# A state-space phase on one core: two of five products on GpSimd, one scan over all sequences of a unit, and a preparation on TensorE and ScalarE

**Trace summary.** One profiled execution on the slowest core, in us unless ns is written; L12 is line 12 of the kernel. 1 busy time (PEld: TensorE's weight loads), 2 busy tenths in 40 slices (PEclk: granted clock), 3 DMA queues, 4 the chain that ended last, 5 costly groups with the idle time before them and its releaser, 6 DMA issues. The chain is left out here.

```text
span 3005.1 us, 36772 instructions
## 1 busy us (share of the span) xinstructions
PE 2406.2 (80%) x11704; PEld 820.5 (27%) x11704; DVE 2497.0 (83%) x3182; ACT 1439.6 (48%) x2428; POOL 1973.8 (66%) x1485
## 2 busy tenths in 40 slices
PE   5878788787878787877777788777888887789898
PEld 1222222221212121212121222212552535542432
DVE  4999999999999999999999998898765556842545
ACT  4444444444445454545444444433655544655565
POOL 6999999999999999999998988977110000100000
PEclk7999999999999999999999987789879897879999
DMA  4223131323131323232222222311000005200000
GB/s 136 77 77 93 57 98 54 96 57 98 60 90 62 88 62 93 62 107 77 87 78 75 76 57 78 93 52 70 32 0 1 1 27 145 66 4 0 1 0 11
DMA packets 90056, 187.40 MB, mean 62 GB/s; under 512 B 13024, under 2 KB 42592, under 8 KB 89248
## 3 DMA queue, kind: packets, MB, share of 16 engines
q1 hardware_dynamic: 89888, 185.35, 21.2%
HBM read 152.88 MB, written 32.42 MB: 62 GB/s over the span
## 5 line engine op out<-in xcount | busy, mean ns | idle before, releaser
L531 POOL TENSOR_TENSOR ssm_weighed<-ssm_state,ssm_c_rep 128x750 f32<-128x750 f32 (+2 forms) x960 | 1356.8, 1425 | 146.4 <-DVE ssm_state L473 122.7
L426 ACT ACTIVATE work<-work,a_neg 128x750 f32<-128x750 f32 (+2 forms) x960 | 784.0, 818 | 1012.1 <-PE work L269 1004.3
L269 PE MATMUL work<-ssm_stack,selector 96*128 96x512 bf16 (+3 forms) x2986 | 778.9, 344 | 445.5 <-DVE ssm_state L473 413.4
L473 DVE TENSOR_TENSOR_SCAN ssm_state<-work,ssm_dbx 128x750 f32<-128x750 f32 (+2 forms) x1022 | 1012.6, 1046 | 4.2 <-ACT work L426 3.9
L319 PE MATMUL ysum<-ssm_weighed,ssm_weights 128*64 128x375 f32 (+1 forms) x3584 | 844.4, 552 | 0.0
L455 DVE TENSOR_TENSOR ssm_dbx<-work,ssm_b_rep 128x750 f32<-128x750 f32 (+2 forms) x640 | 551.2, 861 | 79.7 <-PE work L269 78.4
L269 PEld LDWEIGHTS work<-ssm_stack,selector 96*128 96x128 bf16 x2986 | 186.8, 99 | 1298.8 <-DVE ssm_state L473 836.5
L473 DVE TENSOR_TENSOR_SCAN ssm_state<-work,ssm_pool_dbx 128x187 f32<-128x187 f32 (+2 forms) x514 | 522.2, 1047 | 6.5 <-ACT work L426 5.4
L521 POOL TENSOR_TENSOR ssm_pool_dbx<-ssm_rows_in,ssm_b_rep 128x750 f32<-128x750 f32 (+2 forms) x320 | 456.2, 1426 | 12.8 <-DMA ssm_rows_in<-dx_rows 12.8
L319 PEld LDWEIGHTS ysum<-ssm_weighed,ssm_weights 128*64 128x64 f32 x3584 | 188.7, 143 | 302.6 <-issue 282.6
L825 POOL MEMSET atL3v<- 128x128 f32 x4 | 0.6, 205 | 137.6 <-POOLq L687 137.6
(11 more groups left out here) (433 smaller groups left out, 2443.7 us busy)
## 6 DMA issues: line engine op xcount, KB each, us to landing
ssm_rows_in<-dx_rows SPq DMA_DIRECT2D x512, 187.5 KB, 3.3
split<-ssm_part SPq DMA_DIRECT2D x60, 281.2 KB, 4.1
ssm_stack<-split SPq DMA_DIRECT2D x30, 562.5 KB, 7.1
ssm_rows_in<-dx_rows SPq DMA_DIRECT2D x44, 187.0 KB, 3.2
ssm_rows_in<-dx_rows SPq DMA_DIRECT2D x84, 93.5 KB, 2.7
skewL<-atL2pad SPq DMA_DIRECT2D x16, 282.0 KB, 3.5
dx_rows<-ssm_val SPq DMA_DIRECT2D x12, 375.0 KB, 3.8
atL2sh<-skewL SPq DMA_DIRECT2D x16, 280.5 KB, 3.0
```

Source lines behind the costliest of these rows:

```text
L269: mm = pe.matmul(work[:, start + a:start + b], selector[:, 128 * (k % 16):128 * (k % 16) + 128], stack[gr.i % 2][k // 16][:, 2 * h + t, a: ...
L426: act.activation(work[:, at:at + gr.width], work[:, at:at + gr.width], ACT.Exp, scale=a_neg[:, PAIRS * gr.layer + k:PAIRS * gr.layer + k + ...
L473: op = dve.tensor_tensor_scan(state[u % RING][:, a:a + gr.L], work[:, at + a:at + a + gr.L], source[:, a:a + gr.L], 0.0, ALU.mult, ALU.add)
L531: pool.tensor_tensor(weighed[u % PAST][:, 0:gr.width], state[u % RING][:, 0:gr.width], repeated(c_rep, gr, h), ALU.mult).then_inc(weighed_ ...
```

**Old kernel.**

| | us |
|---|---|
| Median of 3 runs | 3009.99 (3006.36 to 3011.43) |
| Profiled execution's own time | 3006.85 |
| Its span | 3005.1 |
| Busy: TensorE, VectorE, ScalarE, GpSimd | 2406.2, 2497.0, 1439.6, 1973.8 |
| First VectorE product and first scan of the phase | start at 36.69 and 39.53 |
| Layer 2, two groups of 374 columns, 128 units | 1754.14 to 1935.97 |
| Layer 2, group of 748 columns: first product, scans of the last unit | 1935.97, and 2088.82 (four in 1.86) |
| Three units of that group on VectorE without waits | 1938.57 to 1945.50 |
| From 200 to 400 us: TensorE, VectorE, GpSimd busy | 162.14, 196.88, 191.00 of 200 |

**Reference program.**

```python
def _ssm_layer(x, A_log, Dp, W_dbc, W_dt, b_dt):
    A = -jnp.exp(A_log)
    dbc = jnp.einsum('ble,ce->blc', x, W_dbc)
    delta, Bm, Cm = jnp.split(dbc, [DT_RANK, DT_RANK + N_STATE], axis=-1)
    delta = jax.nn.softplus(jnp.einsum('blr,er->ble', delta, W_dt) + b_dt)
    dA = jnp.exp(delta[..., None] * A)
    dBx = (delta * x)[..., None] * Bm[:, :, None, :]
    def combine(c1, c2):
        a1, h1 = c1
        a2, h2 = c2
        return (a1 * a2, h1 * a2 + h2)
    _, hs = jax.lax.associative_scan(combine, (dA, dBx), axis=1)
    y = jnp.einsum('blen,bln->ble', hs, Cm)
    return y + Dp * x
for i in range(NUM_LAYERS):
    x = _ssm_layer(x, A_log[i], D[i], W_dbc[i], W_dt[i], b_dt[i])
    if i < NUM_LAYERS - 1:
        b, l, d = x.shape
        x = x[:, :l // 2 * 2].reshape(b, l // 2, 2, d).mean(axis=2)
```

**Change tried.**

- GpSimd forms the product with B in two units of five (2 and 4) and no longer in one of three. Rows for it come through three buffers.
- One scan goes over all sequences of a unit. So that a sequence begins anew, ScalarE writes zero into the decay at each sequence's first column, in an instruction of its own beside the exponential; single sequences have none.
- Delta is added on TensorE by two float32 products with the identity, and ScalarE takes it out. What is left after each bfloat16 cut is formed on TensorE: the float32 value by the identity, less the parts already cut, by products with minus the identity in bfloat16. ScalarE makes all cuts from the accumulators, in two column halves. VectorE multiplies delta by x. GpSimd has no preparation left.
- The steps stand at other units: the rests from 19 and from 31, the projections for B and C from 44. The selector comes with the weights and isn't built on GpSimd, and the weights come in two loads.

```diff
--- before.py
+++ after.py
-YSEL = SSM_LAYERS * SSM_COLS
-SSM_W = YSEL + 128
+YSEL = SSM_COLS
+IDENT, MINUS = YSEL + 128, YSEL + 256
+SSM_FIRST = YSEL + 320
+SSM_AT = [0, SSM_FIRST, SSM_FIRST + SSM_COLS]
+SELECT = SSM_FIRST + 2 * SSM_COLS
+SSM_W = SELECT + 1024
...
-POOL_EVERY, POOL_AT = 3, 2
-ROWS_IN = 2
-AHEAD = 3 * POOL_EVERY
+POOL_EVERY, POOL_AT = 5, (2, 4)
+ROWS_IN = 3
+AHEAD = 2 * POOL_EVERY
 BANK, PART = 512, SEQ // 2
+REST_AT, BC_AT = (19, 31), 44
...
-    return (u - POOL_AT + POOL_EVERY - 1) // POOL_EVERY
+    return u // POOL_EVERY * len(POOL_AT) + sum(at < u % POOL_EVERY for at in POOL_AT)
+
+
+def pool_unit(n):
+    return n // len(POOL_AT) * POOL_EVERY + POOL_AT[n % len(POOL_AT)]
...
+        def rest_out(gr, n):
+            return y_sum[:, n if gr.i == 0 else gr.i % 2, 0:gr.part]
...
+                def add_delta(gr, n):
+                    part_cols = slice(n * gr.part, (n + 1) * gr.part)
+                    pe.wait_ge(soft_ready, gr.i + 1)
+                    if gr.i and n:
+                        pe.wait_ge(cut_ready[0], rest_count(gr, n - 1, 3))
+                    pe.matmul(rest_out(gr, n), weights[:, IDENT:IDENT + 128], relu[:, part_cols], start=True, stop=False)
+                    pe.matmul(rest_out(gr, n), weights[:, IDENT:IDENT + 128], soft[:, part_cols],
+                              start=False, stop=True).then_inc(rest_ready[0], 1)
+
+                def take_off(gr, t, n, s):
+                    part_cols = slice(n * gr.part, (n + 1) * gr.part)
+                    pe.wait_ge(cut_ready[t], rest_count(gr, n, s - 1) + 1)
+                    if t == 0:
+                        pe.wait_ge(delta_taken, gr.parts_before + n + 1)
+                    elif s == 1 and gr.i and n:
+                        pe.wait_ge(cut_ready[1], rest_count(gr, n - 1, 3))
+                    elif s == 1:
+                        pe.wait_ge(cut_ready[0], 3 * (gr.parts_before + gr.parts))
+                    pe.matmul(rest_out(gr, n), weights[:, IDENT:IDENT + 128], (relu, delta_x)[t][:, part_cols], start=True, stop=False)
+                    for r in range(s):
+                        mm = pe.matmul(rest_out(gr, n), weights[:, MINUS:MINUS + 64].bitcast(BF16), part[:, r, t, part_cols],
+                                       start=False, stop=r == s - 1)
+                    mm.then_inc(rest_ready[t], 1)
...
-                for q in range(4):
+                for q in range(2):
                     for n in range(2):
                         project_bc(groups[0], q, n)
+                for n in range(2):
+                    add_delta(groups[0], n)
+                for t in range(2):
+                    for s in (1, 2):
+                        for n in range(2):
+                            take_off(groups[0], t, n, s)
+                for q in range(2, 4):
+                    for n in range(2):
+                        project_bc(groups[0], q, n)
+                pe.wait_ge(rest_loaded, REST_DMAS)
...
-                        if 20 <= j < 36 and j % 2 == 0 and (j - 20) // 2 < 4 * after.parts:
-                            project_bc(after, (j - 20) // 2 // after.parts, (j - 20) // 2 % after.parts)
+                        for t in range(2):
+                            step = j - REST_AT[t]
+                            if 0 <= step < 6 * after.parts and step % 2 == 0:
+                                n, s = step // 6, step % 6 // 2
+                                if s:
+                                    take_off(after, t, n, s)
+                                elif t == 0:
+                                    add_delta(after, n)
+                        if BC_AT <= j < BC_AT + 16 and (j - BC_AT) % 2 == 0 and (j - BC_AT) // 2 < 4 * after.parts:
+                            project_bc(after, (j - BC_AT) // 2 // after.parts, (j - BC_AT) // 2 % after.parts)
...
-                def cut_first(gr, t):
-                    act.wait_ge(val_ready, 2 * gr.i + t + 1)
-                    if gr.i:
+                def take_delta(gr, n):
+                    act.wait_ge(rest_ready[0], rests_done(gr, 0, n, 0))
+                    act.activation(relu[:, n * gr.part:(n + 1) * gr.part], rest_out(gr, n), ACT.Copy).then_inc(delta_taken, 1)
+
+                def cut(gr, t, n, s):
+                    if t and s == 0:
+                        act.wait_ge(delta_x_ready, gr.i + 1)
+                    else:
+                        act.wait_ge(rest_ready[t], rests_done(gr, t, n, s))
+                    if gr.i and s + n == 0:
                         act.wait_ge(split_stored[0], 32 * gr.i)
                         act.wait_ge(split_stored[1], 32 * gr.i)
-                    act.activation(part[:, 0, t, 0:gr.width], val[t][:, 0:gr.width], ACT.Copy).then_inc(first_cut, 1)
-
-                def cut_second(gr, t):
-                    act.wait_ge(rest_ready, 2 * gr.i + t + 1)
-                    act.activation(part[:, 1, t, 0:gr.width], (soft, relu)[t][:, 0:gr.width], ACT.Copy).then_inc(second_cut, 1)
+                    part_cols = slice(n * gr.part, (n + 1) * gr.part)
+                    source = delta_x[:, part_cols] if t and s == 0 else rest_out(gr, n)
+                    act.activation(part[:, s, t, part_cols], source, ACT.Copy).then_inc(cut_ready[t], 1)
...
-                for n in range(4):
-                    take_bc(groups[0], n // 2, n % 2)
-                cut_first(groups[0], 0)
-                cut_first(groups[0], 1)
-                take_bc(groups[0], 2, 0)
-                take_bc(groups[0], 2, 1)
-                cut_second(groups[0], 0)
-                cut_second(groups[0], 1)
-                take_bc(groups[0], 3, 0)
-                take_bc(groups[0], 3, 1)
+                for n in range(2):
+                    take_delta(groups[0], n)
+                    cut(groups[0], 0, n, 0)
+                for t, s in ((0, 1), (0, 2), (1, 0), (1, 1), (1, 2)):
+                    for n in range(2):
+                        cut(groups[0], t, n, s)
+                    if t == 0:
+                        take_bc(groups[0], s - 1, 0)
+                        take_bc(groups[0], s - 1, 1)
+                for q in range(2, 4):
+                    for n in range(2):
+                        take_bc(groups[0], q, n)
+                act.wait_ge(cleared, 1)
...
-                    act.activation(work[:, at:at + gr.width], work[:, at:at + gr.width], ACT.Exp,
-                                   scale=a_neg[:, PAIRS * gr.layer + k:PAIRS * gr.layer + k + 1]).then_inc(decay_ready, 1)
+                    if gr.layer and u % UNITS == 0:
+                        act.wait_ge(a_signed, gr.layer)
+                    decay = work[:, at:at + gr.width].rearrange("p (s l) -> p s l", s=gr.seqs)
+                    later = decay[:, :, 1:gr.L] if gr.seqs > 1 else decay
+                    op = act.activation(later, later, ACT.Exp, scale=a_neg[:, PAIRS * gr.layer + k:PAIRS * gr.layer + k + 1])
+                    if gr.seqs > 1:
+                        op = act.activation(decay[:, :, 0:1], zeros[:, 0:gr.seqs].unsqueeze(2), ACT.Copy)
+                    op.then_inc(decay_ready, 1)
...
-                        if 21 <= j < 37 and j % 2 == 1 and (j - 21) // 2 < 4 * after.parts:
-                            take_bc(after, (j - 21) // 2 // after.parts, (j - 21) // 2 % after.parts)
-                        if j in (28, 30):
-                            cut_first(after, (j - 28) // 2)
-                        if j in (38, 40):
-                            cut_second(after, (j - 38) // 2)
+                        for t in range(2):
+                            step = j - REST_AT[t] - 1
+                            if 0 <= step < 6 * after.parts and step % 2 == 0:
+                                if t + step % 6 == 0:
+                                    take_delta(after, step // 6)
+                                cut(after, t, step // 6, step % 6 // 2)
+                        if BC_AT < j < BC_AT + 17 and (j - BC_AT) % 2 == 1 and (j - BC_AT) // 2 < 4 * after.parts:
+                            take_bc(after, (j - BC_AT) // 2 // after.parts, (j - BC_AT) // 2 % after.parts)
...
-                    for a in range(0, gr.width, gr.L):
-                        op = dve.tensor_tensor_scan(state[u % RING][:, a:a + gr.L], work[:, at + a:at + a + gr.L],
-                                                    source[:, a:a + gr.L], 0.0, ALU.mult, ALU.add)
-                    op.then_inc(scanned, 1)
-
+                    dve.tensor_tensor_scan(state[u % RING][:, 0:gr.width], work[:, at:at + gr.width], source[:, 0:gr.width],
+                                           0.0, ALU.mult, ALU.add).then_inc(scanned, 1)
+
+                def form_delta_x(gr):
+                    dve.wait_ge(delta_taken, gr.parts_before + gr.parts)
+                    if gr.i:
+                        dve.wait_ge(rows_stored, 16 * gr.i)
+                        dve.wait_ge(cut_ready[1], 3 * gr.parts_before)
```

(135 more changed lines are left out.)

17 lines of the change are left out of this document (removed).

**Effect.** New time over old: 0.9757, so faster.

The changed kernel takes 2933.07 us (2929.15 to 2943.42, four runs) against 3008.18 us (3002.73 to 3011.43): ratio 0.9757, 95% interval 0.9728 to 0.9787, 75 us less. The profiled execution is the slowest of the four, 2943.42 us (span 2940.9), and 64.2 us of span are to be placed. Windows of the trace, cut where the first scan of a stage starts (layer 0, layer 1, the 374-column groups, the last group), before and after; the columns are length, busy time of TensorE, its weight loads, VectorE, ScalarE and GpSimd (instructions), granted clock, DMA share and GB/s.

A forecast was written before the change was run, and what follows sets the result against it. The prediction took VectorE to bound the state-space phase: gross 84 us saved, less 12 us for delta times x, 13 us of waits and some 4 us at the start, net 55 us, giving 2,955 us, range 2,918 to 2,992 us.

The forecast's parts named there:

- the pace: State-space phase: VectorE's unit falls from 2.18 to 2.12 us in layer 0, saving 28 us; layer 1 saves 27 us.
- The last group: Last group of the state-space phase, four scans a unit: from 2.31 to 2.12 us a unit, saving 12 us.
- the waits for TensorE: State-space phase: up to ten more TensorE steps a group make VectorE wait longer before its products, costing 13 us.
- the prediction's case for a slower kernel: State-space phase: each TensorE step delays the scans by some 0.9 us, 117 us in all, about 3,059 us; slower 0.04.
- the narrow groups: Layer 2's narrow units, at 1.42 us: GpSimd allows 1.12, TensorE is near its limit; 0.13 us on 128, saving 17 us.
- delta times x on VectorE: Preparation product moved to VectorE: some 0.83 us in each of 15 groups, costing 12 us.
- the start: First preparation, through TensorE and ScalarE in turn: units start some 4 us later in spite of the smaller first load.

**Why the prediction was right, and where its sum was wrong.**

The prediction forecast 2,955 us with a range down to 2,918; measured were 2933.1 us against 3008.2, 75 us less instead of 55.

**Main cause.** VectorE sets the pace of the state-space phase, and products move from it to a GpSimd that the new preparation has emptied. Neither half does it alone. With the new preparation alone, one of three products on GpSimd and a scan per sequence, the kernel took 3025.0 us; with two of five products on GpSimd added to it 2947.8 us, 77 us less. The same split put alone into the kernel before gave 30 us (3000.5 to 2970.7 us), because GpSimd, which still had the preparation, was busy for 1128.7 of the 1133.8 us of layer 0. The new preparation alone cost 24 us. And six idle additions a group, put on GpSimd in the changed kernel, took back 66 us: 2994.7 us against some 2,929 on that chip, estimated from the ratio 0.9757, as is every value near 2,928 here. In layer 0 they did so for 33.9 of 43.8 us by holding up VectorE's new product, delta times x, and not by GpSimd's own length. The single scans are the smaller part: 20 us between 2947.8 and some 2,928 us, an estimate open by 9 us.

**Right: the pace.** Two of five products and one scan were to bring VectorE from 2.18 us a unit (2.22 with two scans) to 2.12 us. The trace has five units in 10.59 us. Layer 0 was to gain 28 us by it; VectorE's busy time there, without the new product delta times x, fell by 29.3 us. The last group, with four scans a unit before, was to gain 12 us and gained 14.5.

**Wrong in sign: the waits for TensorE.** The prediction added 13 us of waits, since each group brings ten steps more to an engine that was 80% busy. But VectorE's idle time from the first scan to the last went from 61.9 us to 50.2 us, in layer 0 from 26.1 to 13.2 (its waits for TensorE's spreads there from 25.6 to 9.1). Against the sum that is 25 us, more than the whole miss. The reason in layer 0 is TensorE's clock. Before, TensorE stood at 1.2 GHz instead of 2.4 for 129 of 1142 us of layer 0 (granted clock 0.94) by the trace's clock records, 11% of the time, and 25.1 of VectorE's 26.1 idle us are gaps that begin in such a spell or within 2 us of its end; after, it was 40 of 1110 us (0.98). Ten idle steps a group put on TensorE in the kernel before, with nothing else changed, took this time to 30 us, the idle time of VectorE in layer 0 to 6.1 us and the kernel from 3001.6 to 2980.5 us. So the prediction's case for a slower kernel, each step delaying the scans by its own 0.9 us, did not occur either. That the preparation's steps act in the same way agrees with the trace of the new preparation alone: 13.5 us idle in layer 0 at a clock of 0.98, with the old split. The Trainium skill, TensorE: Matmul & The Clock Gate, section "What's actually happening", says that "the default state is throttled, and activity releases the throttle". By that rule more work in an engine's gaps makes the rest of its work faster; these runs agree, with the granted clock of layer 0 going from 0.94 to 0.99 by the idle steps. How much of the 75 us is owed to the clock no run separates, as none put idle steps beside the new split with the preparation left on GpSimd.

**Mis-sized: the narrow groups.** They were to give 17 us and gave 5.3. The prediction took their limit from GpSimd and a guess for TensorE, and left out the way from spread over exponential to scan: VectorE's busy time fell by 7.2 us there, but its idle time grew from 22.8 to 24.7, 17.9 of it waits for the zero write, the last link of that way. With a scan per sequence and no zero writes VectorE still waited 12.3 us for the exponential, and these groups took 171.8 us, less than the 173.7 of the changed kernel. So the zero write explains a part; why the rest of the way is slow for narrow units stays open.

**Mis-sized: delta times x on VectorE.** It was taken at 0.83 us in each of 15 groups, 12 us, from a product that reads an accumulator. It reads two tiles in SBUF, took 18.9 us in all and 1246 ns a time in layer 0, and much more where GpSimd had no gaps, see below.

**Mis-sized: the start.** The first scan was to come 4 us later and came 0.9 us later (40.42 against 39.53 us).

Of the 24 us that the new preparation alone costs, the traces show 11, in layer 1, where delta times x took 1590 ns and VectorE idled 4.9 us more; the other 13 come from the profiled executions, 6.7 us under the median there and 6.4 over it in the kernel before. In the same way the part of the measured 75 us beyond the trace's 64 is scatter of the profiled execution, which was 10 us over its median; 6 us of that stand in the phases that the change leaves as they were.

**What to carry to other kernels.**

Before moving work from the bounding engine to a second one, add up the second one's whole cycle, side work of the next stage included; if the two are within some per cent, empty the second one first and measure both moves together, as each alone can be worth less (30 us here) or cost time (24 us). A step that is added to an engine with gaps isn't a delay to be added to the sum until the gaps and the granted clock have been looked at. A write that mends a boundary (here a zero for each sequence) can take back what it saves where the next instruction waits for it: in the narrow groups the single scans saved 5.0 us and idle time grew by 6.9.

**What the runs showed of the hardware.**

- VectorE's product of two SBUF tiles, 128x750 in float32, took 0.94 us at the start, when GpSimd did nothing, 1.29 us on average in layer 0 beside a GpSimd that was 96% busy, and 5.36 us beside one with a backlog, where, in the case shown, it ended 0.80 us after the last of GpSimd's instructions that followed each other without a gap. Products and scans with one operand in an accumulator kept their 0.91 and 1.70 us in all of these. It holds the other way too: in the changed kernel a weighing of 1.51 us took 2.21 us right when delta times x (1.28 us at 656.43) ran.

```profile
656.43 1.28 DVE L569 TENSOR_TENSOR ssm_delta_x<-ssm_relu,xa 128x750 f32<-128x750 f32 x1
```

```profile
655.40 1.52 POOL L592 TENSOR_TENSOR ssm_pool_dbx<-ssm_rows_in,ssm_b_rep 128x750 f32<-128x750 f32 x1
656.87 2.21 POOL L602 TENSOR_TENSOR ssm_weighed<-ssm_state,ssm_c_rep 128x750 f32<-128x750 f32 x1
```

- The Trainium skill, SBUF — State Buffer, section "SBUF: two separate sides", states that VectorE with two SBUF inputs and GpSimd take one shared port pair as an exclusive lock for a whole instruction. The traces agree: each engine is held up while the other's instruction runs. The case shown adds that a waiting VectorE instruction did not get in between GpSimd's instructions while these followed each other without a gap; it waited through three of them.
- A scan's cost has a fixed part: 1.62 us from start to start for 750 columns, 0.83 us for 375 and 0.44 us for 187, so four scans of 187 take 1.76 us where one of 748 takes 1.62.
- A kernel can be faster with idle work on TensorE: ten steps of one float32 and one bfloat16 product a group made the kernel 21 us faster.
